# A modulation broadcast, the last norm and the expert weights moved in a one-core transformer block

## The edit

The wide broadcast of the modulation rows of batches 2 to 7 is issued in batch 0's last group, behind the key replicas of batch 1, and the wait that stood ahead of it is dropped. In TAIL GpSimd makes only the inverse root of the variance for the last norm; VectorE makes the product and the sum in one instruction for each of the 4 token tiles. The loads of the expert weights are issued ahead of the store of the last norm.

```diff
--- before.py
+++ after.py
@@ -429,8 +429,16 @@
                 if g == 0:
                     sp.wait_ge(s_mod_stored, 16)
                     mod_rest(2 * D, 2 * MOD, s_mod_near_in)
-            sp.wait_ge(s_first_rep_in[GROUPS - 1], (PARTS + 1) * 16)
-            mod_rest(2 * MOD, BATCH * MOD, s_mod_rest_in)
+
+            def load_experts():
+
+                sp.wait_ge(s_t_mm, BATCH * GROUPS * NTU)
+                sp.dma_start(w0_sb.rearrange("p (e f) -> p e f", e=E), w0.rearrange("e d f -> d e f"))\
+                    .then_inc(s_experts_in, 16)
+                sp.dma_start(w1_sb.rearrange("p (e f) -> p e f", e=E), w1.rearrange("e d f -> d e f"))\
+                    .then_inc(s_experts_in, 16)
+                sp.dma_start(w2_sb.rearrange("p (e c d) -> p e c d", e=E, c=FC),
+                             w2.rearrange("e (c p) d -> p e c d", p=P)).then_inc(s_experts_in, 16)
 
             def batch(b, par, kind):
                 for g in range(GROUPS):
@@ -443,6 +451,8 @@
                         keep(1 - par, "k", k_parts, k_scr, b + 1)
                     if g == 3 and kind in (FIRST, MID):
                         stack_k(1 - par, b + 1)
+                    if g == 3 and kind == FIRST:
+                        mod_rest(2 * MOD, BATCH * MOD, s_mod_rest_in)
                     if has(kind, g, 1):
                         m, mg, mpar = n - 1, (g - 1) % GROUPS, par if g else 1 - par
                         sp.wait_ge(s_maxt_out, m + 1)
@@ -451,6 +461,8 @@
                             .then_inc(s_max_in, 16)
                     if g == 1 and kind in (FIRST, MID):
                         keep(1 - par, "q", q_parts, q_scr, b + 1)
+                    if g == 3 and kind == TAIL:
+                        load_experts()
                     if g == 3 and kind != FIRST:
                         apart(sp, met(b))
                         sp.wait_ge(s_ln_h["ln2"], met(b))
@@ -459,14 +471,6 @@
 
             batches(sp, batch)
 
-
-            sp.wait_ge(s_t_mm, BATCH * GROUPS * NTU)
-            sp.dma_start(w0_sb.rearrange("p (e f) -> p e f", e=E), w0.rearrange("e d f -> d e f"))\
-                .then_inc(s_experts_in, 16)
-            sp.dma_start(w1_sb.rearrange("p (e f) -> p e f", e=E), w1.rearrange("e d f -> d e f"))\
-                .then_inc(s_experts_in, 16)
-            sp.dma_start(w2_sb.rearrange("p (e c d) -> p e c d", e=E, c=FC),
-                         w2.rearrange("e (c p) d -> p e c d", p=P)).then_inc(s_experts_in, 16)
 
 
             sp.wait_ge(s_y_stored[0], (MAX_TILES + 1) // 2 * 16)
@@ -584,8 +588,12 @@
                         pool.wait_ge(s_att_mm, met(b - 1))
                         pool.tensor_tensor(wo_ga[:, :], wo_sb[:, :], mod_row(b - 1, GA), ALU.mult)\
                             .then_inc(s_woga_made, 1)
-                    if g == 3 and kind != FIRST:
+                    if g == 3 and kind in (MID, LAST):
                         modulate("ln2", b - 1, h2[:, :, :], SB)
+                    if g == 3 and kind == TAIL:
+                        pool.wait_ge(s_ln_var["ln2"], b)
+                        pool.tensor_tensor(rstd[:, :], var_eps[:, :], neg_half[:, :], ALU.pow)\
+                            .then_inc(s_ln_rstd["ln2"], 1)
 
             pool.wait_ge(s_mod_near_in, 16)
             pool.wait_ge(s_weights_in, 5 * 16)
@@ -984,6 +992,15 @@
                                 norm_var("ln2", b - 1)
                             if u == 4:
                                 centre("ln2", "ln1", b - 1, {MID: b + 2, LAST: BATCH, TAIL: BATCH}[kind], CB)
+                        if u == 5 and g == 3 and kind == TAIL:
+                            dve.wait_ge(s_ln_centred["ln2"], b)
+                            dve.wait_ge(s_ln_rstd["ln2"], b)
+                            dve.wait_ge(s_h2t_mm, b - 1)
+                            dve.wait_ge(s_h2_stored, (b - 1) * 16)
+                            for t in range(NT):
+                                ins = dve.scalar_tensor_tensor(h2[:, t, :], centred[:, t, :], rstd[:, t:t + 1],
+                                                               mod_row(b - 1, SB), ALU.mult, ALU.add)
+                            ins.then_inc(s_ln_h["ln2"], 1)
                         if u == 8 and has(kind, g, 3):
                             m = n - 3
                             mg = (g - 3) % GROUPS
```

## The program it belongs to

```python
mod = (_silu(L0_c) @ L0_wmod).reshape(8, 6, 1, -1)
sa, ca, ga, sb, cb, gb = (mod[:, i] for i in range(6))
ga = (2 * (ga >= 0) - 1) * jnp.maximum(jnp.abs(ga), 0.25)   # gb likewise
h = _layernorm(x) * (1 + ca) + sa
x = x + ga * attention(h)          # softmax(q k^T * 8**-0.5, causal) v, then Wo
h = _layernorm(x) * (1 + cb) + sb
logits = h @ gate_kernel           # top 2 of 8, softmax over the two
x = x + gb * sum_of_2(weight * (silu(h @ w0[e]) * (h @ w1[e])) @ wo[e])
```

## Baseline

| | |
|---|---|
| time, median of 3 runs (lowest to highest) | 684.29 us (680.27 to 691.97) |
| the profiled execution: own time / span | 689.43 us / 687.4 us |
| mean granted TensorE clock | 0.915 |
| busy: PE / DVE / ACT / POOL | 581.0 / 436.7 / 365.5 / 262.4 us |
| granted clock, 42 to 46 / 46 to 58 / 58 to 62 / 62 to 66 us | 0.93 / 0.50 / 0.85 / 1.00 |
| DMA share of 16 engines, 42 to 46 / 46 to 50 us | 1.04 / 0.92 |
| DMA share, 62 to 66 / 66 to 70 / 70 to 74 us | 0.49 / 0.68 / 0.06 |
| wide broadcast (2,304 KB): issue to landing | 8.8 us |
| expert weights (6 MB): first issue / last landing | 423.51 / about 445.5 us |
| last matmul of the slot sums ends | 446.39 us |
| first gather of tokens | 448.40 us |

### One profiled run, no edit

One profiled execution on the slowest core, in us unless ns is written; L12 is line 12 of the kernel. 1 busy time (PEld: TensorE's weight loads), 2 busy tenths in 40 slices (PEclk: granted clock), 3 DMA queues, 4 the chain that ended last, 5 costly groups with the idle time before them and its releaser, 6 DMA issues. The chain is left out here.

```text
span 687.4 us, 16878 instructions
## 1 busy us (share of the span) xinstructions
PE 581.0 (85%) x4924; PEld 415.8 (60%) x4925; DVE 436.7 (64%) x1734; ACT 365.5 (53%) x821; POOL 262.4 (38%) x379
## 2 busy tenths in 40 slices
PE   4369999999979999999999993569999999999910
PEld 1125555555444465555555542469999999999910
DVE  5776978779775787788788765724444444444328
ACT  1025765657654665666666550235555555555533
POOL 5040233324322322323221301047777667767510
PEclk9657999999997997999999997679999999999975
DMA  5576043061340340440610003801111111111267
GB/s 162 164 219 151 16 117 86 27 144 37 88 117 4 78 114 14 99 105 9 149 49 2 17 3 88 293 24 48 46 49 46 46 46 50 46 42 50 42 170 208
DMA packets 38924, 56.11 MB, mean 82 GB/s; under 512 B 7096, under 2 KB 30648, under 8 KB 37728
## 3 DMA queue, kind: packets, MB, share of 16 engines
q1 hardware_dynamic: 30096, 43.95, 24.6%
q0 software_dynamic: 4544, 9.32, 4.6%
q10 hardware_dynamic: 4224, 2.10, 1.0%
HBM read 39.79 MB, written 15.16 MB: 80 GB/s over the span
## 5 line engine op out<-in xcount | busy, mean ns | idle before, releaser
L940 DVE CUSTOM_DVE_ANT_0 masked_s<-s_ps,mask_s 128x256 bf16<-128x256 f32 (+3 forms) x512 | 224.8, 485 | 74.8 <-PE s_ps L1183 66.5
L660 ACT ACTIVATE work<-t_ps 128x512 f32<-128x512 f32 (+2 forms) x384 | 192.5, 530 | 134.7 <-PE t_ps L1199 132.7
L1197 PE MATMUL t_ps<-rep 75*128 75x256 bf16 (+3 forms) x512 | 146.4, 313 | 21.0 <-DMA rep<-max_t 9.0
L1183 PE MATMUL s_ps<-rep 72*128 72x256 bf16 (+3 forms) x512 | 138.6, 317 | 12.5 <-issue 10.0
L1082 DVE TENSOR_TENSOR work<-s_ps,work 128x512 f32<-128x512 f32 x71 | 49.1, 692 | 111.4 <-PE s_ps L1352 111.4
L1199 PE MATMUL t_ps<-mask_t,ident_b 128*128 128x128 bf16 x512 | 105.5, 225 | 0.0
L601 POOL DMA_INDIRECT work<-h_scr,token_i x71 | 71.6, 1008 | 65.3 <-issue 27.8
L1197 PEld LDWEIGHTS t_ps<-rep 75*128 75x128 bf16 x512 | 50.2, 100 | 66.6 <-ACT work L660 35.4
L608 POOL DMA_INDIRECT y_scr<-work,pair_i x71 | 70.1, 987 | 27.8 <-ACT work L721 23.4
L1352 PE MATMUL t_ps<-work,rep 128*128 128x128 f32 x568 | 79.0, 283 | 0.9 <-ACT work L711 0.5
L1211 PE MATMUL pv_ps<-work,v_aug 128*9 128x512 f32 (+3 forms) x1024 | 78.4, 448 | 0.0
(11 more groups left out here) (189 smaller groups left out, 750.4 us busy)
## 6 DMA issues: line engine op xcount, KB each, us to landing
rep<-q_scr SPq DMA_DIRECT2D x21, 384.0 KB
rep<-k_scr SPq DMA_DIRECT2D x7, 1152.0 KB
rep<-in_L_ffn_w SPq DMA_DIRECT2D x2, 2048.0 KB, 11.9
rep<-y_scr SPq DMA_DIRECT2D x16, 256.0 KB, 5.3
q_scr<-split_area SPq DMA_DIRECT2D x24, 128.0 KB, 2.4
k_scr<-split_area SPq DMA_DIRECT2D x24, 128.0 KB, 8.1
mod_rows<-mod_scr SPq DMA_DIRECT2D x1, 2304.0 KB, 8.8
h_scr<-h SPq DMA_DIRECT2D x8, 256.0 KB, 2.3
```

What stands on the lines that cost most here:

```text
L660: act.activation(probs[:, slot, heads[0]:heads[-1] + 1, KT_AT[kt]:KT_AT[kt] + KT_W[kt]], t_ps[u % T_BANKS][:, 0, 0:len(heads) * KT_W[kt]] ...
L940: ins = dve.tensor_tensor_reduce(masked_s[:, u % S_BANKS, i * w:(i + 1) * w], s_ps[u % S_BANKS][:, 0, i * w:(i + 1) * w], mask_s[:, SEQ - ...
L1183: ins = pe.matmul(at, q_rep[par][0:PROD, hd, qt * P:(qt + 1) * P], k_rep[par][0:PROD, hd, 0:w], start=True, stop=True)
L1197: pe.matmul(at, k_rep[par][0:ROWS, hd, kt * P:(kt + 1) * P], q_rep[par][0:ROWS, hd, kt * P:SEQ], start=True, stop=True)
```

## A guess before measuring

The prediction took the kernel as bound by TensorE and its feeding engines, except at a few joints between stages. It summed 684.3 - 1.5 (broadcast) - 1.2 (norm) = 681.6, and a little for the clock: 681.0 us, range 675 to 688.

## On the chip

New time over old: 1.0122, so slower.

The changed kernel takes 693.51 us (median of 6 runs, 691.84 to 696.82) against 685.84 us (680.27 to 692.53). The ratio is 1.0122, 95% interval 1.0081 to 1.0162: slower by about 8 us, inside 2%, and outside the predicted range. The profiled execution took 693.06 us with a span of 691.2 us and a mean clock of 0.917.

A forecast was written before the change was run, and what follows sets the result against it.

The forecast's parts named there:

- The wait for the first row of maxima goes, 3 us: Batch 0: TensorE's 3.17 us wait for a 12 KB row queued behind the broadcast goes, counted as 3 us.
- TensorE will be there 3 to 5 us sooner: Batch 1's first group: TensorE would be ready for it 3 to 5 us sooner, the replicas only about 2.
- The row lands near 74 us, about when batch 1's first group wants it, and some 2 us sooner with the replicas: Batch 1's start: the next row of maxima, behind the moved broadcast, lands near 74; the replicas come about 2 us sooner.
- the forecast for this part: Moving the broadcast, batches 0 and 1: net 1 to 2 us saved after a likely new stall.
- The forecast stall of 2 to 4 us: Batch 1's first group: a new stall of 2 to 4 us was called likely, TensorE gaining more than the replicas.
- 4.7 us for the replicas and 7 to 8 for the broadcast: Ahead of batch 1: time on all 16 DMA engines, from the table's DMA shares, used to place the row's landing.
- Part of the half-clock stretch goes too, up to 3 us: Batch 0, 46 to 58 us: perhaps part of the half-clock stretch goes with the wait, up to 3 us more.
- The last norm saves 1.2 us: Last norm: VectorE replaces GpSimd's multiply and add, saving about 1.2 us, all on the chain to the router.
- the early expert weights give nothing by themselves: After the last norm: loading expert weights 13 us earlier gives almost nothing, only keeps the saved 1.2 us from being lost.
- The strongest way to the other side: Batch 1's start: the moved broadcast holds the maxima for 6 us and drops the clock again, giving 688 us.

## Afterwards

### Why the prediction was wrong

The prediction was 681.0 us, range 675 to 688, from 684.29; measured were 693.51 us and a ratio of 1.0122.

The main cause, shown: the 2,304 KB broadcast, moved behind batch 1's key replicas, holds the 12 KB row of maxima without which batch 1's first group cannot start. With that move alone the kernel had the whole loss (694.5 us, ratio 1.0129); with the move undone and the two other parts kept the loss was gone (ratio 1.001, 0.996 to 1.0059); with the broadcast left at its new place but cut to 64 KB (batches 2 to 7 then use batch 1's rows) it was gone too (ratio 0.9988, 0.9947 to 1.0029).

- "The wait for the first row of maxima goes, 3 us": right, 3.17 us of waiting went and the group started 3.55 us sooner. But it was counted as a gain that lasts. The next row of maxima, issued behind the query replicas and the key stores, was then waited for 4.66 us instead of 1.06, and the group behind that wait ran at half clock, 12.94 us instead of 9.07. "TensorE will be there 3 to 5 us sooner" therefore missed as well: it was ready for batch 1 at 72.86 us, 1.5 us later than before. Even with the broadcast cut to 64 KB the first transposition of batch 1 came at 80.93 us, against 80.47 before, as the lead of 2.4 us was lost in that half-clock group.
- "The row lands near 74 us, about when batch 1's first group wants it, and some 2 us sooner with the replicas": this is the step that failed, at both ends. The row landed at 75.58 us and not near 72, 3.6 us late. The group had its row and started at 71.36 us in the kernel before, not near 74, so the comparison was 2.6 us off; that time stands in the timeline of the kernel before. The two, 6.2 us, make the whole distance from a start 2 us earlier (72 for 74) to one 4.2 us later; the forecast for this part was 1 to 2 us saved. The forecast stall of 2 to 4 us was in itself right (2.72 us), but by luck: TensorE and the row were both late.
- Why the row was late: 4.7 us for the replicas and 7 to 8 for the broadcast were engine time, share times length, about 12 us in all, and not time to land. The row came 15.5 us after the replicas' issue (60.09 to 75.58). With the broadcast cut to 64 KB, what stood behind the replicas landed 9.3 us after its issue; with the whole broadcast it was 15.1 us.
- "Part of the half-clock stretch goes too, up to 3 us": in the profiled execution it did (1.00 from 50 to 58 us). That this came of the move is not shown: with the broadcast moved alone the clock was 0.50 from 46 to 58 us, as in the kernel before. Two new stretches came behind the waits of 4.66 and 2.72 us, where the sum of the forecast had put no cost on the clock. The first cost nothing that lasts with the broadcast there: when the waits were filled with matmuls the clock stayed full, batch 0's last group took 9.16 us instead of 12.9, and batch 1 began no sooner (77.40 us). The second cost 2.7 to 2.9 us: the group behind it took 11.81 us at a fallen clock and 8.94 us filled, 9.11 before.
- "The last norm saves 1.2 us" and "the early expert weights give nothing by themselves": both right by the traces, 1.21 us less from the statistics to the first gather, all of it between the centring and the finished norm (3.68 us before, 2.46 after), and the wait of 3.23 us vanished from beside the chain. No run has the two parts one by one. The store behind the weights took 10.69 us instead of 2.40 and nobody waited for it.
- The strongest way to the other side, a late row and a fallen clock at batch 1's start with 688 us, was in kind the one that came, with a wait of 2.72 us and not 6. It was priced at 7 us over the forecast and put at the upper end of the range; at the first transposition of batch 1 it is 6.9 us over the kernel before.

In sum, by the two profiled executions: +4.2 us at batch 1's start, +2.7 us of clock, -1.2 us at the norm, and -1.9 us in other stretches: 3.8 us between the spans (691.2 and 687.4). The ratio says 5.5 to 11 us. What lies between was not settled: single executions of either kernel lie 5 to 12 us apart, and the stretch from batch 1's first transposition to the last norm's statistics, whose instructions no kernel here changes, was 333.4 to 338.8 us long in the eight profiles. The profiled execution of the kernel before (689.43 us) was one of its slower ones.

That the row is held by what was issued ahead of it, in whatever queue, is shown from both sides. Issued on ScalarE's queue it still came with the broadcast, 9.1 us after its issue, and the first of its packets ran only after 5.3 us; with the broadcast issued 0.8 us behind it on SyncE's, it was there without a wait, and VectorE waited 3.45 us for the broadcast instead (ratio 1.0136, 1.0052 to 1.022). What in the DMA engines keeps the row from its turn is not shown. Neither place in batch 0's last group is good for 2.3 MB, since batch 1's first group needs the row at its start and the broadcast in its fourth unit.

### What to carry to other kernels

Ahead of moving a large transfer, read three times off the timeline at its new place: when each small transfer issued behind it is wanted, when the bulk ahead lands (to landing, not share times length), and when the moved data itself is first read; a wait that is removed is a gain only if neither the next wait nor the clock behind it takes it back. If a transfer must be moved between two stages with no slack in either, split it, so that what the next stage reads goes first; this was not tried here. A gap in front of TensorE cost twice here where nothing behind it could absorb the slow group, and the slow group cost nothing more where a wait for transfers followed.

### What the runs showed of the hardware

- A second queue did not help a small transfer past a large one: 12 KB issued by ScalarE took 9.1 us while SyncE's 2,304 KB were in flight, with no packet of it in the first 5.3 us, and 5.0 us (53.68 to 58.69) beside the query replicas. Issued on SyncE's queue ahead of the 2,304 KB, the row was used 2.3 us after its issue (69.34 to 71.61).
- The 2,304 KB broadcast took 8.8 us to land at its old place, 10.3 us issued behind the row of maxima, and 15.1 us right behind the key replicas.
- Waits of 4.66 and 2.72 us took TensorE's clock to 0.50, 1.2 of 2.4 GHz, and the 32 value matmuls behind them from 2.34 to 4.46 and 3.48 us; with the same waits filled with matmuls on constants the clock stayed at 1.00 and they took 2.34 us. In the run with the broadcast moved alone the clock stood at 0.50 from 46 to 58 us, a wait of 1.02 us came at 59 us, and the matmuls in the same place took 4.04 us, with a clock of 0.57 from 62 to 66 us. In the kernel before, behind the same stretch at 0.50 and a wait of 1.06 us, they took 2.34 us at 1.00. What the clock will do behind one short gap was not to be read from its length alone.
